# Single-tile output projections at the ends of four steps, and a causal mask added by VectorE in eight of sixteen head pairs

**Profile.** One profiled execution on the slowest core, in us unless ns is written; L12 is line 12 of the kernel. 1 busy time (PEld: TensorE's weight loads), 2 busy tenths in 40 slices (PEclk: granted clock), 3 DMA queues, 4 the chain that ended last, 5 costly groups with the idle time before them and its releaser, 6 DMA issues. The chain is left out here.

```text
span 2032.5 us, 31130 instructions
## 1 busy us (share of the span) xinstructions
PE 1905.3 (94%) x13121; PEld 1003.7 (49%) x13121; DVE 908.6 (45%) x1947; ACT 814.5 (40%) x1472; POOL 145.3 (7%) x157
## 2 busy tenths in 40 slices
PE   6999999999999999999989999999999998999998
PEld 3444444444444446555634444444444444566564
DVE  7763464455346254344316514624542462443332
ACT  3553364345435442222325543543543453322221
POOL 2000000000000031011030100100000000310000
PEclk9999999999999999999999999999999999999999
DMA  5000000000000242000010000000000012400000
GB/s 186 18 1 1 1 1 1 1 1 1 1 1 25 51 125 74 1 0 1 1 32 1 1 1 1 2 1 1 1 1 1 1 32 59 120 21 1 21 21 21
DMA packets 47099, 42.35 MB, mean 21 GB/s; under 512 B 14512, under 2 KB 35504, under 8 KB 46704
## 3 DMA queue, kind: packets, MB, share of 16 engines
q1 hardware_dynamic: 46960, 40.36, 6.7%
HBM read 35.31 MB, written 5.05 MB: 20 GB/s over the span
## 5 line engine op out<-in xcount | busy, mean ns | idle before, releaser
L899 DVE TENSOR_REDUCE qp<-banks 128x1 f32<-128x512 f32 (+3 forms) x1024 | 442.0, 485 | 454.9 <-PE banks L617 454.8
L774 ACT ACTIVATE probs<-banks 128x512 f32<-128x512 f32 (+1 forms) x768 | 362.2, 523 | 301.1 <-PE banks L625 300.9
L617 PE MATMUL banks<-k_t,scaled_out 31*128 31x512 f32 (+3 forms) x2048 | 388.5, 474 | 0.0
L625 PE MATMUL banks<-q,k_t 32*128 32x512 f32 (+3 forms) x2048 | 388.5, 474 | 0.0
L1295 PE MATMUL banks<-x_hi,gu 128*128 128x512 f16 (+1 forms) x704 | 268.5, 381 | 0.0
L1295 PE MATMUL banks<-x_lo,gu 128*128 128x512 f16 (+1 forms) x704 | 266.8, 379 | 0.0
L617 PEld LDWEIGHTS banks<-k_t,scaled_out 31*128 31x128 f32 x2048 | 169.1, 185 | 85.6 <-issue 30.8
L593 PE MATMUL banks<-tri,ident_b 128*128 128x128 bf16 (+1 forms) x768 | 186.4, 247 | 26.0 <-DVE qp L899 25.6
L593 PEld LDWEIGHTS banks<-tri,ident_b 128*128 128x128 bf16 x768 | 73.5, 97 | 270.6 <-issue 125.1
L601 PE MATMUL banks<-tri_t,ident_b 128*128 128x128 bf16 (+1 forms) x768 | 179.5, 240 | 0.3 <-ACT probs L774 0.3
L1463 DVE SCALAR_TENSOR_TENSOR hid<-banks,scale_gu,hid 128x512 f32<-128x512 f32 (+1 forms) x88 | 65.9, 749 | 249.1 <-PE banks L1301 243.9
(11 more groups left out here) (168 smaller groups left out, 2124.8 us busy)
## 6 DMA issues: line engine op xcount, KB each, us to landing
wide<-in_gate_q_t SPq DMA_DIRECT2D x20, 256.0 KB, 3.0
wide<-in_up_q_t SPq DMA_DIRECT2D x20, 256.0 KB, 3.4
wide<-in_down_q_t SPq DMA_DIRECT2D x20, 256.0 KB, 4.2
x<-in_Wqkv_t SPq DMA_DIRECT2D x4, 768.0 KB, 9.0
x<-in_x SPq DMA_DIRECT2D x1, 3072.0 KB, 12.9
out<-x SPq DMA_DIRECT2D x3, 1024.0 KB, 4.3
wide<-gate_up_b_parts SPq DMA_DIRECT2D x8, 352.0 KB, 6.0
x<-in_x SPq DMA_DIRECT2D x1, 1024.0 KB, 5.6
```

The lines of the kernel that those rows point to most:

```text
L617: t = pe.matmul(dst[:, o:o + w], q1[r:r + ROWS_S, n % 2, i * P:(i + 1) * P], k_t[r:r + ROWS_S, n % 3, 0:w], start=False, stop=last, skip_g ...
L625: t = pe.matmul(dst[:, o:o + w], k_t[r:r + ROWS_T, n % 3, j * P:(j + 1) * P], q2[r:r + ROWS_T, n % 2, S - w:S], start=False, stop=last, sk ...
L774: act.activation(probs[:, (b * PAIRS + p) % 3, h, o:o + w], room(("T", b, head_unit(p, part, h)))[:, 0:w], ACT.Exp).then_inc(p_ready, 1)
L899: t = dve.tensor_reduce(qp[:, i, 2 * p + h, NEG_MAX:NEG_MAX + 1], src[:, o:o + w], AX.X, ALU.max, negate=True)
```

**Starting point.**

- time, median of 3 runs: 2036.32 us (2032.64 to 2037.23)
- profiled execution: its time, its span: 2034.31 us, 2032.5 us
- PE busy: 1905.3 us, 94% of the span
- weight loads (overlap PE): 1003.7 us, 49%
- DVE busy: 908.6 us, 45%
- ACT busy: 814.5 us, 40%
- granted TensorE clock: 0.989 of full speed

**Reference program.**

```python
scores = jnp.einsum('bqhd,bkhd->bhqk', q, k) * scale   # the first adds a slope per head times (key - query)
scores = jnp.where(causal, scores, -1e30)
probs = jax.nn.softmax(scores, axis=-1)
out = jnp.einsum('bhqk,bkhd->bqhd', probs, v).reshape(B, S, D_MODEL)
x = x + jnp.einsum('bsd,ed->bse', out, Wout)           # output projection and residual
...
x = x + ffn(layernorm(x))                              # after each attention
```

**Modification.** The S mask products of pairs 4 to 11 are dropped. There the first score product of each bank starts the accumulation, and VectorE adds the mask itself and takes the maximum with one tensor_tensor_reduce that reads PSUM and a wider mask tile, and writes back to PSUM (the tile `tri` becomes 640 columns, zeros ahead of the triangle). The attention rows of the batch before are transposed one tile at a time inside steps 3 and 4, and copied by ScalarE between its exponentials; four buffers hold them in place of two. The projection's products of one tile each are then done at the ends of steps 4, 6, 8 and 10. The last batch's four tiles interleave transposes and products. To make room, the tile `sd` (the feed-forward part's output scale) moves into the feed-forward's own memory, and its load moves from the end of the attention to the start of the feed-forward part.

```diff
@@ -223,7 +222,6 @@
             sp.dma_start(ad_raw[:, 0:whole, :], a["down_A"][0:whole * P, :].rearrange("(c p) r -> p c r", p=P))\
                 .then_inc(ad_in, 16)
             sp.dma_start(ad_raw[0:I_FFN - whole * P, whole, :], a["down_A"][whole * P:I_FFN, :]).then_inc(ad_in, 16)
-            sp.dma_start(sd[:], bcast(a["down_scale"])).then_inc(sd_in, 16)
             for rs, part in ((0, 0), (1, 1), (2, 0), (3, 0)):
                 sp.dma_start(bd_raw[rs * RANK:(rs + 1) * RANK, :], down_b_dram[part]).then_inc(bd_in, 16)
 
@@ -242,8 +240,8 @@
                 ("qp", [P, NT, H, HW], F32), ("v_aug", [P, NT, H, HW], F32),
                 ("probs", [P, 3, 2, TRI], F32), ("q2", [P, 2, S], F32),
                 ("k_t", [P, 3, S], F32), ("o_s", [P, S], F32),
-                ("attn", [P, NT, D], F32), ("o_t", [P, 2, D], F32),
-                ("tri", [P, 2, P], BF16), ("tri_t", [P, 2, P], BF16), ("ident_b", [P, P], BF16), ("gains", [P, 4, QUADS], F32),
+                ("attn", [P, NT, D], F32), ("o_t", [P, NT, D], F32),
+                ("tri", [P, S + P], BF16), ("tri_t", [P, 2, P], BF16), ("ident_b", [P, P], BF16), ("gains", [P, 4, QUADS], F32),
                 ("stats", [P, 160], F32))
             kp = wide[:, 0:NT * H * HW].rearrange("p (i h d) -> p i h d", i=NT, h=H)
             tmp = wide[:, NT * H * HW:NT * H * HW + 4 * D].rearrange("p (u d) -> p u d", u=4)
@@ -362,6 +360,12 @@
                     return b, s // 2 - 3
                 return (b - 1, QUADS - 2 + s // 2) if b >= 1 and s in (0, 2) else None
 
+            def sent(b, s):
+                return (b - 1, s // 2 - 2) if b >= 1 and s in (4, 6, 8, 10) else None
+
+            def masked_by_vector(p):
+                return 4 <= p < 12
+
             def head_unit(p, part, h):
                 return (p * 3 + part) * 2 + h
 
@@ -379,23 +383,28 @@
                                 uses.append(("T", turned[0], head_unit(turned[1], part, h)))
                     if s == STEPS - 1 and b + 1 < B:
                         uses += [("project", b + 1, u) for u in range(8, 12)]
-                    if s in (3, 4) and b >= 1:
-                        uses += [("out", b - 1, 2 * (s - 3) + half) for half in range(2)]
+                    if sent(b, s) is not None:
+                        uses.append(("out",) + sent(b, s))
                 return uses + [("out", B - 1, i) for i in range(NT)]
 
             def turn_uses():
                 uses = [("q1", 0, 0), ("k", 0, 0)]
                 for b, s in ALL_STEPS:
+                    sending = s in (3, 4) and b >= 1
                     if next_quad(b, s) is not None:
-                        uses += [("q1", b, next_quad(b, s)), ("k", b, next_quad(b, s))]
+                        uses.append(("q1", b, next_quad(b, s)))
+                    if sending:
+                        uses.append(("attn", b - 1, 2 * (s - 3)))
+                    if next_quad(b, s) is not None:
+                        uses.append(("k", b, next_quad(b, s)))
                     if maxed_quad(b, s) is not None:
                         uses.append(("q2", b, maxed_quad(b, s)))
+                    if sending:
+                        uses.append(("attn", b - 1, 2 * (s - 3) + 1))
                     if ending(b, s) is not None:
                         uses.append(("o",) + ending(b, s))
                     if 12 <= s < 16 and b < B:
                         uses.append(("norm", b + 1, s - 12))
-                    if s in (3, 4) and b >= 1:
-                        uses += [("attn", b - 1, 2 * (s - 3)), ("attn", b - 1, 2 * (s - 3) + 1)]
                     if s == STEPS - 1 and b + 1 < B:
                         uses += [("q1", b + 1, 0), ("k", b + 1, 0)]
                 return uses + [("attn", B - 1, i) for i in range(NT)]
@@ -590,8 +599,9 @@
                     def masks(b, p, part, turned, h):
                         if p is not None:
                             dst, o, w = take(("S", b, head_unit(p, part, h))), (3 * P, 2 * P, P)[part], (1, 2, 1)[part]
-                            pe.matmul(dst[:, o:o + w * P], ident_b[:], tri[:, 0:w, :].rearrange("p u k -> p (u k)"),
-                                      start=True, stop=False, skip_group_check=True)
+                            if not masked_by_vector(p):
+                                pe.matmul(dst[:, o:o + w * P], ident_b[:], tri[:, S - P:S - P + w * P], start=True, stop=False,
+                                          skip_group_check=True)
                         if turned is not None:
                             dst = take(("T", turned[0], head_unit(turned[1], part, h)))
                             if part == 1:
@@ -615,7 +625,9 @@
                                     n, r = quad(b, p // 2), (2 * (p % 2) + h) * HW
                                     dst = room(("S", b, head_unit(p, part, h)))
                                     t = pe.matmul(dst[:, o:o + w], q1[r:r + ROWS_S, n % 2, i * P:(i + 1) * P],
-                                                  k_t[r:r + ROWS_S, n % 3, 0:w], start=False, stop=last,
+                                                  k_t[r:r + ROWS_S, n % 3, 0:w],
+                                                  start=(masked_by_vector(p) and at == 0),
+                                                  stop=(masked_by_vector(p) or last),
                                                   skip_group_check=True)
                                     if last:
                                         t.then_inc(s_ready, 1)
@@ -659,23 +671,21 @@
                             t = pe.transpose(TURN_BANK[:, k * P:(k + 1) * P], attn[:, i, k * P:(k + 1) * P], ident[:])
                         t.then_inc(a_turned, 1)
 
-                    def output(b, m):
-                        turn_attn(b, 2 * m)
-                        turn_attn(b, 2 * m + 1)
-                        if b == 0 and m == 0:
+                    def output(b, tiles):
+                        if b == 0 and tiles[0] == 0:
                             pe.wait_ge(wo_in, 16)
-                        for half in range(2):
-                            i = 2 * m + half
+                        for i in tiles:
                             dst = take(("out", b, i))
                             pe.wait_ge(a_t_ready, b * NT + i + 1)
                             for k in range(NK):
-                                t = pe.matmul(dst, o_t[:, i % 2, k * P:(k + 1) * P], wo[:, k, :],
+                                t = pe.matmul(dst, o_t[:, i, k * P:(k + 1) * P], wo[:, k, :],
                                               start=(k == 0), stop=(k == NK - 1))
                             t.then_inc(out_ready, 1)
 
                     def step(b, s):
                         p, turned = scored(b, s), turning(b, s)
                         projecting = s >= PAIRS and b + 1 < B
+                        sending = s in (3, 4) and b >= 1
                         if projecting:
                             project(b + 1, 2 * (s - PAIRS))
                         masks(b, p, 0, turned, 0)
@@ -685,6 +695,8 @@
                             values(*ending(b, s), (1, 2, 3))
                         masks(b, p, 0, turned, 1)
                         products(b, p, 0, turned)
+                        if sending:
+                            turn_attn(b - 1, 2 * (s - 3))
                         if projecting:
                             project(b + 1, 2 * (s - PAIRS) + 1)
                         masks(b, p, 1, turned, 0)
@@ -694,6 +706,8 @@
                             turn_q_with_max(b, maxed_quad(b, s))
                         masks(b, p, 1, turned, 1)
                         products(b, p, 1, turned)
+                        if sending:
+                            turn_attn(b - 1, 2 * (s - 3) + 1)
                         masks(b, p, 2, turned, 0)
                         if starting(b, s) is not None:
                             values(*starting(b, s), (0,))
@@ -704,8 +718,8 @@
                         if 12 <= s < 16 and b < B:
                             take_turn(("norm", b + 1, s - 12))
                             norm.turn(pe, Q0 + b + 1, s - 12, TURN_BANK)
-                        if s in (3, 4) and b >= 1:
-                            output(b - 1, s - 3)
+                        if sent(b, s) is not None:
+                            output(b - 1, (sent(b, s)[1],))
                         if s == STEPS - 1 and b + 1 < B:
                             project(b + 1, 4)
                             turn_q(b + 1, 0)
@@ -726,8 +740,11 @@
                     project(0, 5)
                     for b, s in ALL_STEPS:
                         step(b, s)
-                    for m in range(2):
-                        output(B - 1, m)
+                    turn_attn(B - 1, 0)
+                    for i in range(NT):
+                        if i + 1 < NT:
+                            turn_attn(B - 1, i + 1)
+                        output(B - 1, (i,))
 
                 @block.scalar
```

(56 more changed lines are left out.)

**Estimate beforehand.** It took attention as bound by nearly always issuing TensorE, with brief waits for VectorE each step. Savings of 17, 5, 4 and 2 us against 10 us given back and 5 us of losses made -13 us: 2023 us, range 2006 to 2042.

**Effect.** Change in run time: -1.1%.

The changed kernel takes 2013.49 us (median of 4 runs, 2012.22 to 2013.91) against 2036.78 us before (median of 4, with one run more than in the table above): 23.3 us less, ratio 0.9885 with the 95% interval 0.9872 to 0.9899. The profiled execution has a span of 2011.6 us against 2032.5 us, 20.9 us less; the profiled execution of the kernel before took 2034.31 us, 2.5 us less than the median.

A forecast was written before the change was run, and what follows sets the result against it.

The forecast's parts named there:

- The mask products: Attention scores: 384 of 768 S mask products dropped, 31 us if all on the path; about two thirds is, counted as 17 us.
- VectorE's dearer operation: Masked pairs: write back and accumulated output likely add 0.12 us per operation, eight per pair, two to six on the chain: 10 us back.
- The projection's single tiles at the step ends: Ends of even steps: tiles fill TensorE's 0.31 us wait for the normalisation, 18 steps, about 5 us saved with the later VectorE.
- The transposes in steps 3 and 4: End transposes (1.83 us) go, part 1's next transpose waits some 1.5 us behind ScalarE; 12 steps save about 4 us.
- The tails: Last batch's four tiles, transposes and products interleaved: 2 us saved.
- The losses of 5 us: VectorE's value work uncovered at the end of step 3, and scale table loaded at the feed-forward's start: together 5 us lost.
- The forecast's way to a slower kernel: Masked pairs: operation 0.25 us dearer, its chain sets the pace, 22 us back; step 3 and 4 stalls doubled; 2044 us; slower 0.18.

The follow-up runs named there:

- the masks alone: Kernel before with only the mask change (VectorE masks pairs 4 to 11), projection left at the ends of steps 3 and 4: 2032.33 us, ratio 0.9989.
- the projection alone: Kernel before with only the output projection moved as in the change, TensorE still writing the mask of all sixteen pairs: 2028.45 us, ratio 0.9966.

**Why the prediction was right in its direction and short of the gain.**

The forecast was 2023 us, 13 us less than before, and the kernel took 2013.5 us, 23.3 us less. (An attention batch is 18 steps here, and a step scores one pair of heads, in three parts.) The main cause is a shorter schedule on TensorE in steps 3 to 11 of the attention batches: 14.7 us of the 20.9 us between the two traces. A further 7.3 us lie in steps 12 and 13, whose work is unchanged, because TensorE ran there at full clock more often: two such steps took 15.99 us at a granted clock of 1.00 and about 17.4 us or more with a stretch at half clock, which in batches 1 to 3 of both attentions fell into five of six before and into one after the change. The clock took 2.0 us back in the first 73 us of the trace. The schedule alone is 15.6 us, near the forecast 13, but most of its terms were off in opposite directions: that the sum is so near is luck.

**The mask products: right in sum, wrong in both terms.** The forecast was that two thirds of the dropped products lie on the path (17 us saved) and that VectorE's dearer operation gives 10 us back. Neither follows from the forecast's own numbers: two thirds of 31 us are 21 us, and two to six operations of 0.12 us in each of 64 pairs are 15 us or more. With the masks alone steps 3 to 11 were 6.3 us shorter, near the net 7 us, so both terms were too large and the errors cancelled. Only the odd steps gained much, 7.5 us in all: up to 0.26 us each of the estimated 0.48 us dropped. Steps 6, 8 and 10 were each about 0.1 us longer, 2.3 us in all; that TensorE waits there for VectorE's maxima, so that the dropped products shorten nothing, agrees with these lengths but was not tested by itself. The price of the new operation was overrated: guessed at 0.12 us each, it came to 0.05 us in a row of four (1.63 us against 1.42 us), since the 141 ns read of each maximum overlaps the next operation.

**The projection's single tiles at the step ends: right mechanism, undersized.** The forecast had 0.31 us of waiting filled at 18 step ends, about 5 us with the later VectorE. A tile costs 3.53 us where there is nothing to fill (with the four tiles behind steps 5, 7, 9 and 11) and 3.01 us behind steps 6, 8 and 10, so 0.52 us is hidden, 9.4 us in all; the version with the tiles at the odd ends took 2029.3 us, the change 2013.5 us. VectorE's normalisation and its maxima of part 2 run under the products there. The two halves of the change help each other: steps 3 to 11 are 5.7 us shorter with the projection alone, 6.3 us with the masks alone, and 14.7 us with both, 2.7 us more than the sum. Nearly all of this lies at those ends: a tile hides 0.36 us there with the mask products on TensorE and 0.52 us with the masks on VectorE, whose chain is then longer.

**The transposes in steps 3 and 4: the wait right, the saving missed.** The forecast had the transposes and copies at the ends of the two steps gone (1.83 us each) against a new wait behind ScalarE's exponentials and copy of 1.5 us inside the step, and 4 us saved in 12 steps. The wait came: the stretch from part 0 to part 1 of step 3 grew from 2.18 to 3.63 us, by 1.45 us. The saving did not: between the kernel with the masks alone and the change, steps 3 and 4 of a batch became 10.44 us shorter, and the three tiles that left them are 10.59 us at 3.53 us each, so the two steps lost 0.9 us in six batches. At the ends of the steps themselves 1.0 us (step 3) and 1.6 us (step 4) went beside the tiles, and not 1.83 us; the new waits of 1.45 and 1.36 us took that back.

**The tails: right.** The forecast was 2 us for the last batches' four tiles, with transposes and products interleaved. At full clock the stretch from the last scores to the last tile's final product took 23.15 us before and 22.26 us after, 0.9 us less per attention; with a stretch at half clock in it, 24.66 and 23.94 us.

**The losses of 5 us: mostly did not come.** VectorE's value work at the end of step 3, no longer covered by products, was to cost time. The stretch from part 0 to part 1 of step 4 takes 3.51 us, no longer than the 3.63 us of step 3, where the wait is for ScalarE, so it adds nothing that can be seen there. The later load of the scale table was the other part; behind the last projections the two feed-forward parts are together 0.8 us longer. The forecast's way to a slower kernel ended near 2044 us; by its own terms (12 us more for the operation, 18 us for twelve waits of 1.5 us doubled) it would be 2053 us, and neither of the two came.

**The clock: missing from the forecast.** The forecast has no term for the granted clock. Neither half of the change keeps it up: with the projection alone and with the masks alone all six batches had a stretch at half clock in steps 12 and 13, and these two took 2028.5 and 2032.3 us, together 10.2 us of the 23.3 us. The clock also differs between executions of one kernel: with the masks alone one took 2026.8 us at a mean granted clock of 0.991 and another 2037.5 us at 0.983. What brings the stretches back is not settled. The length of a batch fits in two runs. In the change a batch takes 167.7 us without a stretch; with 8.4 us of added products, 1.39 us in each of six hand-overs from one batch to the next, it took 169.1 us, five of six batches had a stretch, which made them 170.6 us, and 17.3 us of the gain were gone. With 3.2 us added it took 168.2 us, three of six had one, and 1.7 us of the gain were gone, which is not clear of noise. The third run speaks against it: the kernel before with 8.4 us added, a batch of 171.4 us, should have met fewer stretches than the five before and nearly paid the products back, and it took 8.4 us longer, with three of six. The law behind it stays open.

**What to carry to other kernels.**

Put work that needs no fresh result of another engine where the busiest engine waits for one, and read that wait from the timeline of just that step: the same 3.5 us of products cost 3.0 us behind one step and 3.5 us behind the next. Dropping instructions from a busy engine pays only in the parts of a step that it sets itself; here an estimated 0.48 us of dropped products shortened one step by 0.26 us and the next not at all. When a change to a periodic kernel brings more, or its halves less, than the schedule shows, compare the granted clock of the stretches that were not touched before looking for another mechanism.

**What the runs showed of the hardware that was not expected.**

A wait of the same 1.30 us ahead of the same products was followed by half the TensorE clock in one execution and by full clock in another. In a kernel of equal batches the stretches at half clock can return in every batch at nearly the same place: with the projection alone they began at 310.4, 481.1 and 651.8 us, 170.7 us apart, while a batch took 170.6 us. Executions of one kernel differ in their mean granted clock, and the time mostly goes with it: with the masks alone from 2026.8 us at 0.991 to 2037.5 us at 0.983.

VectorE's read of an accumulated maximum lasts 141 ns, yet the next operation starts with it, so four operations that add a mask and take the maximum, with their reads, took 0.21 us more than four plain reductions.
